# The end of a four-layer program: the last expert's last pair in two pieces, and the last norm on VectorE

## The diff under test

For the last pair of expert 7, silu, `h`, high part and low part are each made in two pieces of 256 columns, one block `m` each, with semaphores of their own. The up product of the second piece goes into a gate bank that is free by then, so that each piece has its own bank. `last_down` does the same 24 matmuls as `down(7)` in another order: for each tile first the six that need only the first pair and then the rest as their waits come. The last norm is computed as `(acc - mean) * root + x`, both steps on VectorE, the subtraction ahead of the wait for the root; ScalarE's pass is gone.

```diff
+        last_up = (u_bank[1], g_bank[0])
+        def last_piece(i):
+            return (E4 * PAIRS - 1) % 2, i, slice(i * OWN, (i + 1) * OWN)
...
@@ ScalarE
+                    if n == PAIRS * E4 - 1:
+                        act.wait_ge(s_y, NO * (e - 1))
+                        for i in range(2):
+                            slot, i, half_ = last_piece(i)
+                            act.activation(sg[:, slot, i, :], g_bank[mp][:, half_], ACT.Silu).then_inc(s_last_silu, 1)
+                        for i in range(2):
+                            slot, i, half_ = last_piece(i)
+                            act.wait_ge(s_last_h, i + 1)
+                            act.activation(h_hi[:, e % 2, 2 * mp + i, :], h[:, slot, i, :], ACT.Copy)\
+                                .then_inc(s_last_hh, 1)
+                        continue
...
-            for t in range(NO):
-                addn.take_x(act, t)
@@ VectorE
+                    if n == PAIRS * E4 - 1:
+                        dve.wait_ge(s_hl, n - 1)
+                        for i in range(2):
+                            slot, i, half_ = last_piece(i)
+                            dve.wait_ge(s_u, n + i + 1)
+                            dve.wait_ge(s_last_silu, i + 1)
+                            dve.tensor_tensor(h[:, slot, i, :], sg[:, slot, i, :], last_up[i][:, 0:OWN], ALU.mult)\
+                                .then_inc(s_last_h, 1)
+                        for i in range(2):
+                            slot, i, half_ = last_piece(i)
+                            dve.wait_ge(s_last_hh, i + 1)
+                            dve.tensor_tensor(h_lo[:, e % 2, 2 * mp + i, :], h[:, slot, i, :],
+                                              h_hi[:, e % 2, 2 * mp + i, :], ALU.subtract).then_inc(s_last_hl, 1)
+                        continue
...
             for t in range(NO):
-                addn.add(dve, t, acc[:, t, :])
+                dve.wait_ge(addn.norm.s_moments, t + 1)
+                dve.tensor_scalar(acc[:, t, :], acc[:, t, :], addn.norm.moments[:, t, 0:1], None, ALU.subtract)\
+                    .then_inc(s_centered, 1)
+            for t in range(NO):
+                dve.wait_ge(s_centered, t + 1)
+                dve.wait_ge(addn.norm.s_rstd, t + 1)
+                dve.scalar_tensor_tensor(x[:, PRE + t, :], acc[:, t, :], addn.norm.moments[:, t, 1:2],
+                                         x[:, PRE + t, :], ALU.mult, ALU.add).then_inc(addn.s_x, 1)
@@ TensorE, up(e)
+                            if (n, i) == (PAIRS * E4 - 1, 1) and wt is up_w:
+                                pe.wait_ge(s_silu, n)
+                                out = last_up[1][:, 0:OWN]
...
+                            if n == PAIRS * E4 - 1 and wt is up_w:
+                                ins.then_inc(full, 1)
...
+            def last_down():
+                e = E4 - 1
+                pe.wait_ge(s_down_lo, DOWN * (e - AHEAD4 + 1))
+                pe.wait_ge(s_acc, NO * (e - 1))
+                def products(m, t, start, stop, low):
+                    y, tok = y_bank[e % 2][t][:, 0:HID], slice(t * P, (t + 1) * P)
+                    w_hi, w_lo = down_w(e, m)
+                    if low:
+                        return pe.matmul(y, h_lo[:, e % 2, m, tok], w_hi, start=False, stop=stop, skip_group_check=True)
+                    pe.matmul(y, h_hi[:, e % 2, m, tok], w_hi, start=start, stop=False, skip_group_check=True)
+                    return pe.matmul(y, h_hi[:, e % 2, m, tok], w_lo, start=False, stop=False, skip_group_check=True)
+                pe.wait_ge(s_hl, PAIRS * E4 - 1)
+                for t in range(NO):
+                    for m in range(2):
+                        products(m, t, m == 0, False, False)
+                        products(m, t, False, False, True)
+                    for m in range(2, M4):
+                        pe.wait_ge(s_last_hh, m - 1)
+                        products(m, t, False, False, False)
+                    for m in range(2, M4):
+                        pe.wait_ge(s_last_hl, m - 1)
+                        ins = products(m, t, False, m == M4 - 1, True)
+                    ins.then_inc(s_y, 1)
...
-            down(E4 - 1)
+            last_down()
```

More of the change, by code:

```diff
@@ L369, in top_p_ffn @@
         s_acc = c.sem("acc_done")
+        s_last_silu, s_last_h = c.sem("last_silu"), c.sem("last_h")
+        s_last_hh, s_last_hl = c.sem("last_h_hi"), c.sem("last_h_lo")
+        s_centered = c.sem("acc_centered")
         def parts(e, cols):
@@ L575, in up @@
                                                  k == 0, k == KH - 1)
-                        ins.then_inc(full, 1)
+                            if n == PAIRS * E4 - 1 and wt is up_w:
+                                ins.then_inc(full, 1)
+                        if n < PAIRS * E4 - 1 or wt is gate_w:
+                            ins.then_inc(full, 1)
                     if e == 1 and mp == 0:
                         turn_logits()
+            def last_down():
[21 more added lines that the diff above has]
+                    ins.then_inc(s_y, 1)
             def down(e):
```

## The computation

```python
def _layernorm(x, axis=-1, eps=1e-05):
    m = jnp.mean(x, axis=axis, keepdims=True)
    v = jnp.var(x, axis=axis, keepdims=True)
    return (x - m) / jnp.sqrt(v + eps)

def _L1_ffn_ref(hidden_states, router_w, gate_w, up_w, down_w):
    ...
    w = _top_p_weights(probs, TOP_P)
    out = jnp.zeros_like(x)
    for e in range(n_exp):                      # 8 experts, H = 256, I = 512
        g = jax.nn.silu(x @ gate_w[e].T)
        u = x @ up_w[e].T
        y = g * u @ down_w[e].T
        out = out + y * w[:, e:e + 1]
    return out.reshape(s, b, h)

x = x + _layernorm(_L1_ffn_ref(_layernorm(x, axis=-1), ...), axis=-1)
```

## Baseline

| What | us |
|---|---|
| median of 3 runs (lowest to highest) | 256.06 (255.84 to 256.11) |
| profiled execution's own time | 256.15 |
| its span, slowest of 8 cores (spans 252.7 to 254.4) | 254.4 |
| TensorE matmuls busy | 230.2 (90%) |
| VectorE busy | 170.3 (67%) |
| ScalarE busy | 156.9 (62%) |
| GpSimd busy | 134.9 (53%) |

### One profiled run, no edit

How to read it: one execution, slowest core, us unless ns; L and a number is a source line. 1 busy time by engine, 2 the same in 40 slices (tenths; PEclk the granted TensorE clock), 3 DMA queues, 4 the chain that set the end, 5 groups by cost and what they waited for, 6 DMA issues and landing times.

```text
span 254.4 us, 4334 instructions; the slowest of 8 cores (252.7 to 254.4 us)
## 1 busy us (share of the span) xinstructions
PE 230.2 (90%) x1535; PEld 190.4 (75%) x1535; DVE 170.3 (67%) x360; ACT 156.9 (62%) x307; POOL 134.9 (53%) x172
## 2 busy tenths in 40 slices
PE   7999999997899994989898999989999699999971
PEld 7888778886476663668576554668999699999970
DVE  3984593878678999777475332583548876777764
ACT  6559777227457884785247988745776167456521
POOL 5146393456139765568760545576546175586202
PEclk9999999999999998999999999999999999999998
DMA  6996000000000000005996000000007427330001
GB/s 169 335 326 233 1 3 0 0 3 0 3 3 0 1 0 0 1 3 129 303 340 221 0 0 3 1 3 0 1 3 249 135 115 243 116 138 3 1 0 41
DMA packets 3333, 19.88 MB, mean 78 GB/s; under 512 B 1008, under 2 KB 1264, under 8 KB 2032
## 3 DMA queue, kind: packets, MB, share of 16 engines
q1 hardware_dynamic: 3312, 19.61, 24.3%
HBM read 19.34 MB, written 0.26 MB: 77 GB/s over the span
## 4 chain that ended last, share of the span: by engine, by line
PE 61%; DVE 18%; ACT 8%; POOL 6%; issue 5%; POOLq 1%; DVEq 0%; ACTq 0%
PE ffn_bank L83 7%; PE ffn_bank L85 7%; PE ffn_bank L84 7%; PE attn_bank L83 5%; PE attn_bank L96 4%; PE attn_bank L85 4%; PE attn_bank L84 3%; PE ffn_bank L96 3%; PE attn_bank L1142 3%; PE attn_bank L1124 3%; POOL all_w_lo L324 2%; POOL ffn_h_lo L1302 2%; DVE ffn_square_up L1427 2%; DVE ffn_pair L490 2%; DVE ffn_h L521 1%
## 5 line engine op out<-in xcount | busy, mean ns | idle before, releaser
L85 PE MATMUL ffn_bank<-ffn_xT_hi,all_w_lo 128*128 128x256 f32 (+2 forms) x136 | 39.4, 290 | 0.0
L324 POOL TENSOR_TENSOR all_w_lo<-all_w,third_w_hi 128x512 fp32r<-128x512 f32 x16 | 22.4, 1433 | 14.9 <-ACT third_w_hi L320 14.9
L324 POOL TENSOR_TENSOR all_w_lo<-all_w,ffn_w_hi 128x512 fp32r<-128x512 f32 x16 | 22.0, 1408 | 13.3 <-ACT ffn_w_hi L320 13.3
L439 ACT ACTIVATE ffn_h_hi<-ffn_h 128x512 fp32r<-128x512 f32 x16 | 10.1, 632 | 28.2 <-DVE ffn_h L521 28.2
L85 PEld LDWEIGHTS ffn_bank<-ffn_xT_hi,all_w_lo 128*128 128x128 f32 (+1 forms) x136 | 25.4, 187 | 0.5
L1302 POOL TENSOR_TENSOR ffn_h_lo<-ffn_h,ffn_h_hi 128x512 fp32r<-128x512 f32 x14 | 18.6, 1330 | 10.3 <-ACT ffn_h_hi L1358 10.2
L83 PE MATMUL ffn_bank<-ffn_xT_hi,ffn_w_hi 128*128 128x256 f32 x64 | 18.4, 287 | 2.0 <-DVE ffn_h L521 2.0
L894 POOL TENSOR_TENSOR attn_at<-attn_at,attn_tri 128x256 f32<-128x256 f32 (+1 forms) x12 | 10.9, 917 | 17.4 <-ACT attn_at L953 17.4
L524 DVE TENSOR_TENSOR ffn_h_lo<-ffn_h,ffn_h_hi 128x512 fp32r<-128x512 f32 x16 | 11.7, 733 | 11.2 <-ACT ffn_h_hi L439 11.2
L83 PE MATMUL ffn_bank<-ffn_xT_hi,third_w_hi 128*128 128x256 f32 x64 | 18.3, 286 | 0.3 <-POOL all_w_lo L324 0.3
L84 PE MATMUL ffn_bank<-ffn_xT_lo,third_w_hi 128*128 128x256 f32 x64 | 18.1, 283 | 0.0
(11 more groups left out here) (376 smaller groups left out, 765.3 us busy)
## 6 DMA issues: line engine op xcount, KB each, us to landing
all_w<-w SPq DMA_DIRECT2D x8, 1536.0 KB, 8.9
all_w<-w SPq DMA_DIRECT2D x1, 3216.0 KB, 18.1
attn_staged<-w SPq DMA_DIRECT2D x3, 512.0 KB, 7.7
all_w<-w SPq DMA_DIRECT2D x1, 1024.0 KB, 20.0
all_x<-x SPq DMA_DIRECT2D x2, 256.0 KB, 3.6
attn_staged<-w SPq DMA_DIRECT2D x1, 280.0 KB, 5.2
out<-all_x SPq DMA_DIRECT2D x2, 128.0 KB, 1.7
all_carry<-carry SPq DMA_DIRECT2D x1, 0.5 KB, 8.6
```

The costliest lines, as they stand in the source:

```text
L85: return pe.matmul(out, w_lo, x_hi, start=False, stop=stop, skip_group_check=True)
L324: return eng.tensor_tensor(self.lo[:, at, cols], self.staged[:, at, cols], self.hi[e % len(self.hi)][:, cols], ALU.subtract)
```

## Measured

Faster: a run takes 0.89% less time than it did.

The changed kernel takes 254.22 us (median of five executions), the kernel before beside it 256.11 us; the ratio is 0.9911, 95% interval [0.9888, 0.9934], which is 2.3 us less (1.7 to 2.9). Two of the five executions were disturbed and count in that median but not in the ratio; the other three took 253.61, 253.65 and 254.22 us.

The account below looks back on a forecast made before the run. At the program's end a chain of engines was taken as the bound, TensorE not limiting throughout and VectorE becoming the limit after the change. Savings of 1.55 + 0.65 - 0.1 = 2.1 us gave 254.0 us, range 253.3 to 255.0.

Parts of the forecast that it names:

- the term for the way to tile 1's add: End of program, VectorE: tile 1's add starts near 247.3 us rather than 248.86, 1.55 us saved.
- the one for the norm: Behind tile 1's add: the final ScalarE pass (0.51 us, ending 0.68 us after VectorE's sum) disappears, counted as 0.65 us saved.
- the 0.1 us given back: At the very end: tile 0's final pass just ahead of tile 1's and closer output transfers lose 0.1 us.
- The predicted way to no gain: Last pair to output: dearer piece hand-offs, GpSimd's root stretched, second output queued; about 256.0 us; within 0.2% had chance 0.06.
- TensorE hardly waits, and could gain 1.73 us: After expert 6's down products: six matmuls needing only the pair before cover the last pair's finish, gaining 1.49 + 0.24 us.
- VectorE becomes the limit and lets 1.55 us through: After expert 6's products: VectorE's adds end near 246.1 us, tile 0's add and statistics take 1.2 more; 1.55 us saved.
- The worry that tile 0's last pass stands in the way of tile 1's: Last norm on VectorE: tile 0's final pass now stands just ahead of tile 1's, part of 0.1 us lost.

## Afterwards

### Why the prediction was right, and where its steps missed

**The main cause.** TensorE used to stand 1.73 us from expert 6's last product to the first product of the last expert, waiting for the last pair of hidden columns to pass through ScalarE and VectorE. The new order gives it the first pair's products to do meanwhile. Shown: the gap is 0.12 us in the changed kernel, the usual distance of two matmuls; with that order alone the kernel took 255.54 us beside 256.51 (ratio 0.9955, interval 0.9923 to 0.9988), and its last section, from VectorE's first product of expert 7 to the end of the span, was 1.17 us shorter. The whole change saves 2.17 us in that section (12.85 to 10.68 us, mean of the cores), and 2.3 us by the timed ratio (0.9911).

**The time and its direction.** 254.0 us with a range of 253.3 to 255.0 was predicted, and 254.22 us measured; faster was right. That the sum came so close is in part luck: the term for the way to tile 1's add (1.55 us) was 0.1 us too large on the mean of the cores, the one for the norm (0.65 us) 0.1 us too small, and the 0.1 us given back did not come. Two of the terms came out at about their size partly for other reasons than given. The predicted way to no gain was that hand-offs of the pieces hold TensorE up as long as before, that the subtractions stretch GpSimd's 0.55 us step, and that the second output waits behind the first. None of it occurred: TensorE went on without a stop, the step took 0.55 us again, and on the median core the output landed as soon behind the last pass as before.

**TensorE hardly waits, and could gain 1.73 us.** This held. The last 24 products run without a visible stop, 3.00 us on the mean of a late and an on-time core alike. On cores whose TensorE was on time, tile 1's last add, VectorE's add of the last expert's result, came 1.63 to 1.67 us earlier.

**VectorE becomes the limit and lets 1.55 us through.** This step failed at its last link. As far as tile 0's add VectorE did set the pace on the slowest core: it ran expert 6's two adds and that one without a gap, from 245.49 to 246.75 us. But it had finished tile 0's statistics at 247.43 us, TensorE ended at 247.52, and tile 1's add started at 247.54: there TensorE was the later one, if only by 0.1 us. The sum had expert 6's adds end 4.5 us after VectorE's first product of expert 7 and allowed 1.2 us for tile 0's add and statistics; they ended after 4.42 us and took 1.07. The cleanest proof is six extra matmuls (0.71 us) put ahead of expert 6's products: in the kernel before they cost that section nothing (12.85 us with and without) and only shortened TensorE's stand from 1.49 to 0.78 us of the chain; in the changed kernel all of it showed at the end (10.68 to 11.45 us). Had VectorE held up tile 1's add, part of it would have been hidden.

**What the sum lacked: late cores.** A wait that is removed also stops covering for lateness. On three of the eight cores of the changed kernel's profiled execution TensorE reached expert 6's last product about 0.5 us later than on the others, counted from VectorE's first product of expert 7, the start of the last section; they are the cores whose granted clock had fallen some 45 us earlier (last section of this text). Before, such cores ended level with the rest (12.85 us); now they take 10.96 to 11.05 us in place of 10.44 to 10.56. So the add of tile 1 gained 1.65 us on cores on time and 1.1 us on late ones, 1.45 on the mean, close to the 1.55 of the sum by a different route. On late cores the two pieces bring nothing beyond the order: with order and pieces, but the old norm, tile 1's add started 6.08 to 6.20 us into that section on five late cores, and with the order alone 6.11 us into it on the one late core.

**The pieces.** Alone they shorten the stand to 1.26 to 1.30 us and bring the add 0.41 us forward (255.77 us beside 256.51). Together with the order they matter only on cores on time: tile 1's add starts 5.6 us into the last section there, against 6.07 with the order alone.

**The last norm, 0.65 us.** The mechanism held and the size came to 0.74 us. 0.61 us is ScalarE's pass and its hand-off: the last work ended 1.19 us behind the root before and 0.58 us now. The other 0.13 us was not in the sum: GpSimd's first step of tile 1's root took 0.22 us in place of 0.36 (last section of this text). The worry that tile 0's last pass stands in the way of tile 1's was groundless: the two subtractions together took 0.58 us, not 0.84, tile 0's pass ended at 249.60, and VectorE then still waited 0.16 us for the root. The subtractions' mean of 334 ns beside 418 for a two-tensor operation of that size agrees in direction with the Trainium skill, "VectorE: DVE Perf Modes", section "The perf-mode tier table", where a float32 tensor_scalar within SBUF runs at twice the rate of a tensor_tensor. By that page an operation of 256 elements would be 133 ns shorter, an estimate from its 0.96 GHz; the trace has 84 ns.

**The 0.1 us given back by the closer transfers.** On the median core nothing was given back: 2.16 us from the last pass to the span's end before, 2.15 after. On the slowest core it was 0.13 us (2.12 to 2.25). Single cores took up to 2.50 us with the new norm alone, but also up to 2.48 us with the pieces alone and the old norm, so this is not shown to come from closer transfers.

### What to carry to other kernels

When the last engine of a chain waits for the whole of its input, look first for work in its own queue that needs only the part that is already there: reordering alone brought 1.2 of the 2.2 us here without making any step shorter. Cutting the input in two brought 0.4 us to the last add alone and as much on top of the order, but there only where the engine was on time; the new norm, a change of its own, brought 0.7 us up to the last pass. Before counting a removed wait as gain, ask what it was covering for: once it is gone, a late start of that engine reaches the end, as the 0.5 us of the late cores did here. To find out which engine owns a stretch, add a known amount of work to it and see whether the end moves.

### What the runs showed of the hardware

**Late cores are those whose clock fell early in the last layer.** In all eight profiled executions, the cores with a late TensorE at the end are exactly those with a mean granted clock of 0.86 in the stretch from 198 to 210 us; on all others it is 1.00. Two cores of the kernel after in that stretch, core 0 late and core 1 on time (us, then busy time and count of TensorE, its weight loads, VectorE, ScalarE and GpSimd, then the granted clock, DMA share, GB/s):

```profile
198.00:210.00 12.00, 9.95 (x71) 9.77 (x70) 8.78 (x14) 6.21 (x12) 5.94 (x4) 0.86 0.44 132
...
198.00:210.00 12.00, 9.44 (x79) 9.06 (x77) 8.80 (x13) 6.00 (x12) 5.93 (x4) 1.00 0.48 147
```

In the kernel before, two matmuls of core 0 started 2.32 us apart at that place, and soon after it ran matmuls 0.21 us apart for 3.2 us before it returned to 0.12; on core 1 two started 2.50 us apart, and it stayed at full clock. 0.21 against 0.12 us fits a fall to 1.2 from 2.4 GHz. That the fall came behind a stand agrees with the Trainium skill, "TensorE: Matmul & The Clock Gate", section "Part 1: The HAM clock gate", by which a gate passes fewer pulses when the array has been idle; why core 1 kept its clock after as long a stand is not explained by these runs.

The 16 slow matmuls cost some 1.4 us, an estimate (16 times the difference of 0.21 and 0.12), and 45 us later 0.5 to 0.6 us of it still showed. A part was taken up on the way: on cores on time TensorE stood once more some 8 us on, with two matmuls about 0.6 us apart, for the low part of a weight that GpSimd makes, and on late cores it did not (core 1 of the kernel before):

```profile
208.53 0.28 PE L85 MATMUL ffn_bank<-ffn_xT_hi,all_w_lo 128*128 128x256 f32 x1
209.21 0.39 PE L83 MATMUL ffn_bank<-ffn_xT_hi,third_w_hi 128*128 128x256 f32 x1 [0.40 <-POOL all_w_lo L324]
```

**GpSimd beside VectorE.** The first step of tile 1's root, one column per partition, took 0.36 us when VectorE's scalar_tensor_tensor on two operands in SBUF (`acc` and `x`) stood beside it and 0.22 us beside the subtractions, on every core of these kernels to within 0.01 us. The next step also started sooner, 0.31 us behind its start in place of 0.44, so it is not the record alone that is shorter. The timeline of GpSimd in the kernel before, tile 0's step, with VectorE idle for most of it, and tile 1's:

```profile
248.70 0.21 POOL L108 TENSOR_SCALAR ffn_out_moments<-ffn_out_moments 128x1 f32<-128x1 f32 x1 [11.83 <-DVE ffn_out_moments L134]
...
250.11 0.36 POOL L108 TENSOR_SCALAR ffn_out_moments<-ffn_out_moments 128x1 f32<-128x1 f32 x1 [0.55 <-DVE ffn_out_moments L134]
```

And in the kernel after both again. Here tile 0's step ran beside tile 1's add (247.54), a scalar_tensor_tensor that reads one of its operands from PSUM, and took no longer than the one of the kernel before:

```profile
247.52 0.21 POOL L108 TENSOR_SCALAR ffn_out_moments<-ffn_out_moments 128x1 f32<-128x1 f32 x1 [10.32 <-DVE ffn_out_moments L134]
...
248.79 0.22 POOL L108 TENSOR_SCALAR ffn_out_moments<-ffn_out_moments 128x1 f32<-128x1 f32 x1 [0.41 <-DVE ffn_out_moments L134]
```

The second step of tile 1's root, the power, took 0.55 us beside VectorE's last pass for tile 0 in the kernel after and 0.55 us with VectorE idle in the kernel before, so it was not held.
